# Moving a band's Q and K operands through device memory: one store and three loads each, where twelve SBUF-to-SBUF transfers each stood

**Trace summary.** One profiled execution on the slowest core, in us unless ns is written; L12 is line 12 of the kernel. 1 busy time (PEld: TensorE's weight loads), 2 busy tenths in 40 slices (PEclk: granted clock), 3 DMA queues, 4 the chain that ended last, 5 costly groups with the idle time before them and its releaser, 6 DMA issues.

```text
span 4445.9 us, 136686 instructions
## 1 busy us (share of the span) xinstructions
PE 4294.6 (97%) x53320; PEld 3080.7 (69%) x53320; DVE 3773.5 (85%) x7716; ACT 3657.7 (82%) x5377; POOL 3446.2 (78%) x4092
## 2 busy tenths in 40 slices
PE   3899999999999999999999999999999999999997
PEld 2577777777777777777767777767777777777775
DVE  4788888888888888888888888888888888888884
ACT  2788888888888888888888888888888888888884
POOL 0687887887887887887888888788788788788775
PEclk9899999999999999999999999999999999999998
DMA  3455555555555555555555555555555555555551
GB/s 78 125 138 142 139 138 143 137 138 141 138 138 140 140 139 138 140 139 140 139 139 138 141 140 137 140 141 137 142 139 137 143 136 139 141 138 138 140 135 47
DMA packets 593555, 600.06 MB, mean 135 GB/s; under 512 B 76558, under 2 KB 540560, under 8 KB 590352
## 3 DMA queue, kind: packets, MB, share of 16 engines
q1 hardware_dynamic: 592912, 591.32, 50.9%
HBM read 197.69 MB, written 135.40 MB: 75 GB/s over the span
## 4 chain that ended last, share of the span: by engine, by line
DVE 42%; PE 34%; issue 12%; POOL 11%; ACT 1%; SPq 1%; DMA 0%; POOLq 0%; DVEq 0%; ACTq 0%
PE ps L379 32%; DVE ln_u L735 8%; DVE ln_u L739 8%; POOL a_lo L1070 7%; DVE o_norm L844 6%; DVE ps L813 5%; POOL a_hi L1068 3%; DVE q_nat L780 2%; DVE recip L835 2%; DVE y L807 2%; DVE v_nat L794 2%; PE ps L426 2%; DVE o_lo L800 2%; DVE ln_u L732 1%; DVE maxima L819 1%
## 5 line engine op out<-in xcount | busy, mean ns | idle before, releaser
L1062 POOL TENSOR_TENSOR p_lo<-prob,p_hi 100x512 f16<-100x512 f32 x1024 | 1255.5, 1231 | 637.0 <-ACT p_hi L1001 637.0
L1000 ACT ACTIVATE prob<-ps 100x512 f32<-100x512 f32 x1024 | 612.7, 598 | 137.7 <-PE ps L379 136.3
L844 DVE TENSOR_TENSOR o_norm<-ps,recip 64x128 f32<-64x128 f32 x2048 | 591.3, 289 | 49.4
L1088 POOL TENSOR_TENSOR g_lo<-g,g_hi 128x512 f16<-128x512 f32 x512 | 594.8, 1162 | 41.0
L1001 ACT ACTIVATE p_hi<-ps 100x512 f16<-100x512 f32 x1024 | 616.3, 602 | 0.0
L379 PEld LDWEIGHTS ps<-v_win,p_hi 100*128 100x128 f16 x8192 | 484.1, 98 | 182.9 <-issue 15.8
L813 DVE TENSOR_REDUCE ps<-ps 128x8 f32<-128x800 f32 x512 | 509.3, 995 | 83.8 <-PE ps L379 79.7
L379 PE MATMUL ps<-w_hi,g_hi 128*128 128x256 f16 x2048 | 560.8, 274 | 0.0
L379 PE MATMUL ps<-w_lo,g_hi 128*128 128x256 f16 x2048 | 560.7, 274 | 0.0
L379 PE MATMUL ps<-w_hi,g_lo 128*128 128x256 f16 x2048 | 560.6, 274 | 0.0
L379 PE MATMUL ps<-v_win,p_hi 100*128 100x65 f16 x8192 | 515.6, 193 | 23.4 <-POOL p_lo L1062 15.8
(11 more groups left out here) (103 smaller groups left out, 11974.3 us busy)
## 6 DMA issues: line engine op xcount, KB each, us to landing
keys<-k_win SPq DMA_DIRECT2D x1536, 100.0 KB, 2.2
v_win<-v_rows SPq DMA_DIRECT2D x1024, 101.6 KB
queries<-q_nat SPq DMA_DIRECT2D x1536, 64.0 KB
v_rows<-v_nat SPq DMA_DIRECT2D x256, 260.0 KB, 5.4
xin<-in_x_dram SPq DMA_DIRECT2D x128, 512.0 KB, 4.5
out_dram<-y SPq DMA_DIRECT2D x256, 256.0 KB, 3.1
queries<-in_query_mask_dram SPq DMA_DIRECT2D x128, 160.0 KB
keys<-in_mlp_w_dram SPq DMA_DIRECT2D x2, 512.0 KB, 6.3
```

What stands on the lines that cost most here:

```text
L844: s = v.tensor_tensor(o_norm[r, c], av[r, :, HD * e:HD * e + HD], recip[c % 2][r].to_broadcast([NQ, PAIRS, HD]), ALU.mult)
L1000: act.activation(prob[b][0:NK], ps[0:NK, B_ST + b, :], ACT.Exp, scale=INV * INV).then_inc(prob_ready, 1)
L1062: pool.tensor_tensor(p_lo[b][0:NK], prob[b][0:NK], p_hi[b][0:NK], ALU.subtract).then_inc(p_lo_ready, 1)
L1088: pool.tensor_tensor(g_lo[:, m, :], g32[:, m, :], g_hi[:, m, :], ALU.subtract).then_inc(g_lo_ready, 1)
```

**Old kernel.**

| what | before |
|---|---|
| median time of 3 runs | 4446.93 us (4442.1 to 4447.7) |
| the profiled execution's own time | 4447.71 us |
| span of the profile | 4445.9 us, 136686 instructions |
| busy, share of the span | PE 97%, DVE 85%, ACT 82%, POOL 78%, PEld 69% |
| DMA queue q1 | 592912 packets, 591.32 MB, 50.9% of 16 engines |
| transfers a band: Q, K | 12 of 64.0 KB, 12 of 100.0 KB, and the query mask of 160.0 KB |

**Task.**

```python
def arsinh_norm(x, w, b):
    return w * jnp.arcsinh(x) + b

def na2d(x, qkv_w, qkv_b, proj_w, proj_b, num_heads=8, k=3):
    B, H, W, C = x.shape
    hd = C // num_heads
    q, kk, v = jnp.split(x @ qkv_w + qkv_b, 3, axis=-1)
    q = q.reshape(B, H, W, num_heads, hd) * hd ** (-0.5)
    ri, ci = nbr_idx(H, k)[:, None, :, None], nbr_idx(W, k)[None, :, None, :]
    nb_k = kk[:, ri, ci].reshape(B, H, W, k * k, num_heads, hd)   # 9 neighbours
    nb_v = v[:, ri, ci].reshape(B, H, W, k * k, num_heads, hd)
    attn = softmax(jnp.einsum('bijnd,bijmnd->bijnm', q, nb_k))
    return jnp.einsum('bijnm,bijmnd->bijnd', attn, nb_v).reshape(B, H, W, C) @ proj_w + proj_b

h1 = arsinh_norm(h, n1_w, n1_b)
h = h + na2d(h1, qkv_w, qkv_b, proj_w, proj_b)
h2 = arsinh_norm(h, n2_w, n2_b)
return h + gelu(h2 @ mlp_w1 + mlp_b1) @ mlp_w2 + mlp_b2
```

**Change tried.** Each step now stores `q_nat` of band t + 2 and `k_win` of band t + 1 whole to device memory, in one transfer each. Three loads each bring them back to the partitions where the score products want them, Q's at the start of the next step and K's later in the same step. The heads' order in `keys` becomes the order in which they lie in device memory. ScalarE and GpSimd, which write `q_nat` and `k_win`, now wait for the stores and no longer for the copies.

```diff
--- before.py
+++ after.py
@@ -51,7 +51,7 @@
 N_LOADS = 14 + 2 * PAIRS
 N_ZERO = 11
 V_BV, V_ALL = 1, 23
-Q_DMAS, K_DMAS, V_DMAS = 3 * HPG + 1, 3 * HPG, 2
+Q_DMAS, K_DMAS, V_DMAS = 4, 3, 2
 
 
 B_S, B_ST, B_AV = 3, 5, 7
@@ -113,6 +113,8 @@
     x_rows = x.rearrange("i r j c -> (i r j) c")
     out_rows = out.rearrange("i r j c -> (i r j) c")
     v_rows = nc.dram_tensor("v_rows", (V_ROWS, 2 * VROW), F16).ap()
+    q_rows = [nc.dram_tensor(f"q_rows{i}", (P, 2, HEADS // HPG * TILES * NQ), F16).ap() for i in range(2)]
+    k_rows = [nc.dram_tensor(f"k_rows{i}", (P, 2, HEADS // HPG * TILES * NK), F16).ap() for i in range(2)]
 
     with ExitStack() as ctx:
         def sb(name, shape, dt):
@@ -191,6 +193,7 @@
         w_in, pads_in, marks_in, x_in, v_out = sem("w_in"), sem("pads_in"), sem("marks_in"), sem("x_in"), sem("v_out")
         q_in = [sem("q_in0"), sem("q_in1")]
         k_in = [sem("k_in0"), sem("k_in1")]
+        q_out, k_out = sem("q_out"), sem("k_out")
         v_in = [sem("v_in0"), sem("v_in1")]
         y_out = [sem("y_out0"), sem("y_out1")]
         zeroed, setup_v, setup_pe, keys_zeroed = sem("zeroed"), sem("setup_v"), sem("setup_pe"), sem("keys_zeroed")
@@ -237,7 +240,7 @@
 
         def key_window(par, head, c):
 
-            at = (head * TILES + c) * NK
+            at = ((head % HPG * G + head // HPG) * TILES + c) * NK
             return keys[:, par, at:at + P]
 
         def query_tile(par, head, c):
@@ -292,28 +295,40 @@
 
                 sp.dma_start(xin[:], x_rows[bass.ds(t * TOK, TOK)].rearrange("(k p) c -> p k c", p=P)).then_inc(x_in, 16)
 
-            def place_queries(t, par, b):
+            def store_q(t, par):
 
                 sp.wait_ge(q_lo_ready, signals(t, G, G))
+                sp.wait_ge(q_in[par], landed(t - 2, Q_DMAS))
+                sp.dma_start(q_rows[par].rearrange("p l z -> p (l z)"), q_nat[par][:].rearrange("p l g c q -> p (l g c q)")
+                             ).then_inc(q_out, 16)
+
+            def load_q(t, par, b):
+
+                sp.wait_ge(q_out, signals(t, 16, 16))
                 sp.wait_ge(pe_st, signals(t - 2, TILES, TILES))
+                stored = q_rows[par].rearrange("(n d) l z -> d n l z", d=HD)
                 for part, lo in enumerate((0, 0, 1)):
-                    for n in range(HPG):
-                        sp.dma_start(queries[par][HD * part:HD * part + HD, n].rearrange("d g c q -> d (g c q)"),
-                                     q_nat[par][HD * n:HD * n + HD, lo].rearrange("d g c q -> d (g c q)")
-                                     ).then_inc(q_in[par], 16)
+                    sp.dma_start(queries[par][HD * part:HD * part + HD].rearrange("d n g c q -> d n (g c q)"),
+                                 stored[:, :, lo]).then_inc(q_in[par], 16)
                 sp.dma_start(queries[par][MASK0:MASK0 + 2 * WIN].rearrange("k n g c q -> k (n g c q)"),
                              query_mask_c[b]).then_inc(q_in[par], 16)
 
-            def place_keys(t, par):
+            def store_k(t, par):
 
                 sp.wait_ge(win_main, signals(t, 1, 1))
                 if has(t + 1):
                     sp.wait_ge(win_bottom, signals(t, 1, 1))
+                sp.wait_ge(k_in[par], landed(t - 2, K_DMAS))
+                sp.dma_start(k_rows[par].rearrange("p l z -> p (l z)"), k_win[par][:].rearrange("p l g c k -> p (l g c k)")
+                             ).then_inc(k_out, 16)
+
+            def load_k(t, par):
+
+                sp.wait_ge(k_out, signals(t, 16, 16))
+                stored = k_rows[par].rearrange("(n d) l z -> d n l z", d=HD)
                 for part, lo in enumerate((0, 1, 0)):
-                    for n in range(HPG):
-                        to = keys[HD * part:HD * part + HD, par, 0:HEADS * TILES * NK].rearrange("d (g n k) -> d g n k", g=G, n=HPG)
-                        sp.dma_start(to[:, :, n], k_win[par][HD * n:HD * n + HD, lo].rearrange("d g c k -> d g (c k)")
-                                     ).then_inc(k_in[par], 16)
+                    to = keys[HD * part:HD * part + HD, par, 0:HEADS * TILES * NK].rearrange("d (n z) -> d n z", n=HPG)
+                    sp.dma_start(to, stored[:, :, lo]).then_inc(k_in[par], 16)
 
             def store_v(t):
 
@@ -354,12 +369,15 @@
             def step(t, u):
                 par = u % 2
                 if has(t + 1):
-                    place_queries(t + 1, 1 - par, (t + 1) % BPI)
-                    place_keys(t + 1, 1 - par)
+                    load_q(t + 1, 1 - par, (t + 1) % BPI)
+                    store_k(t + 1, 1 - par)
                 if has(t + 4):
                     sp.wait_ge(pe_x, signals(t + 3, G, G))
                     load_x(t + 4)
+                if has(t + 1):
+                    load_k(t + 1, 1 - par)
                 if has(t + 2):
+                    store_q(t + 2, par)
                     store_v(t + 2)
                 if has(t - 2):
                     store_y(t - 2, 0)
@@ -951,7 +969,7 @@
             def q_high(t, par, g):
                 act.wait_ge(pe_q, signals(t, G, g + 1))
                 if g == 0:
-                    act.wait_ge(q_in[par], landed(t - 2, Q_DMAS))
+                    act.wait_ge(q_out, signals(t - 2, 16, 16))
                 act.activation(q_nat[par][:, 0, g].rearrange("p c q -> p (c q)"), ps[:, Q_BANK[g], :],
                                ACT.Identity, bias=bqk[:, g:g + 1]).then_inc(q_hi_ready, 1)
 
@@ -967,7 +985,7 @@
 
                 if lo == 0:
                     act.wait_ge(k_hi_ready, signals(t, G, G))
-                    act.wait_ge(k_in[par], landed(t - 2, K_DMAS))
+                    act.wait_ge(k_out, signals(t - 2, 16, 16))
                 else:
                     act.wait_ge(k_lo_ready, signals(t, G, G))
                 for g in range(G):
@@ -1105,7 +1123,7 @@
 
             def windows_top(t, par):
 
-                pool.wait_ge(k_in[par], landed(t - 2, K_DMAS))
+                pool.wait_ge(k_out, signals(t - 2, 16, 16))
                 for lo in range(2):
                     for g in range(G):
                         s = pool.tensor_copy(window_rows(par, lo, g)[:, :, 0], windows_of(TS - 1, lo, g))
```

**After the run.** Slower: a run takes 0.82% more time than it did.

| | before | after |
|---|---|---|
| median of 6 runs | 4446.27 us (4441.9 to 4447.7) | 4480.74 us (4478.32 to 4487.38) |
| span of the profile | 4445.9 us | 4485.6 us |
| PE idle in the span | 151.3 us (4445.9 - 4294.6) | 182.1 us (4485.6 - 4303.5) |

The changed kernel takes 1.0082 times as long (95% interval 1.0072 to 1.0093), some 34 us more. The profiled execution of the changed kernel was the slowest of its six (4487.38 us), so the two spans differ by more, 39.7 us. Lines of the changed kernel stand 15 to 18 higher in the listing: L397 is the helper of all matmuls (L379 before), L349 the V gathers (L334), L338 V's store (L323).

What follows compares the result with a forecast made beforehand. The prediction took VectorE and TensorE to bound the steady steps. Its terms summed to 0 us a band, with a few us at most from the pipeline's fill, giving 4448 us, range 4436 to 4530 us.

Steps and rivals of the forecast that it cites:

- the steady steps are bound by VectorE and TensorE: Steady steps: the chain that ended last is 42% DVE and 34% PE, SyncE's queue 1%, DMA 0%.
- SyncE's freed issue time gains nothing: SyncE's queue: eight issues replace 24 copies of Q and K; the freed time is not on the chain, so no direct gain.
- the 12 forecast: SyncE's queue: some 12 us of issue time freed in a step of some 33 us.
- K still lands in time: Next band's first scores: keys land near 2051.3, with 0.9 us to spare, against 4.7 us before.
- The estimate of 180 KB per us: DMA rate for K's store and loads, from 100 KB in 2.2 us and 512 KB in 4.5 us.
- x in the queue could make the keys late: x's load between K's store and loads: keys 1.4 us behind first scores, up to 4627 us; slower by any way 0.36.
- the V gathers have about the room they had: V gathers, issued from 2052.66: about the same room as before, as for Q's loads.
- The sum is 0 us a band: Whole steady step: no gain or loss a band; the pipeline's fill changes by a few us at most.
- the upper part of the range: Whole kernel: forecast 4448 us, range up to 4530 us; slower was given 0.36.

**Why the kernel became slower, and where the prediction missed it.**

The main cause: V's store to device memory, which the change doesn't touch, lands later, because bytes of x, K and Q (512, 1200 and 512 KB) are issued in one burst just ahead of it. Each of its two transfers took 5.4 us from issue to landing before and 9.1 after; the gathers of V's windows wait for it, and TensorE's loader waited for them 70.2 us in 103 times (3.7 us before). TensorE's idle time rose by 30.8 us in the profiled executions, and the kernel's median time by 34 us. With V's store issued ahead of Q's, and nothing else changed, V landed in 7.7 us and the kernel took 4447.33 us, that of before. With Q's store kept ahead and x's load moved behind V's store, which also let K's loads go out sooner, it landed in 6.0 us, and the kernel took 4445.4 us. With 512 KB of constants put ahead of V's store in the first of these it landed in 9.1 us again, and the kernel took 4510.21 us.

The Trainium skill, DMA: Bandwidth & Descriptors, section Queues, rings and completion order, says that each DMA engine takes the descriptors of one queue in ring order. These runs agree: one store of the same size lands in 6.0 to 9.1 us by what was put ahead of it.

Point by point:

- **That the steady steps are bound by VectorE and TensorE, and SyncE's freed issue time gains nothing: right.** The 24 copies took some 17.5 us of issue a step, the eight transfers take 3.6 us, so that 14 us came free and not the 12 forecast. The variants of the change in which V is in time took 4445.4 to 4449.0 us, with 1.0003 to 1.0008 times the time before. None was faster.
- **That K still lands in time, since its store and then its three loads fit before the next band's first scores: right, by other terms.** The prediction had 6.1 us for K's store and 8.3 us for its loads, and 0.9 us to spare. The store took 3.3 us and the loads 7.1, but in one step the loads went out only at 2026.73, since x's load stood ahead of them and waited until 2026.30 for TensorE's transposes. They landed about 2.9 us before the first scores (2034.9 against 2037.80). The estimate of 180 KB per us, taken from an old copy and x's load, was too low for the store.
- **That x in the queue could make the keys late and the kernel slower by up to 1.4 us a band: it didn't happen.** TensorE waited for keys 9.0 us in 2 times in the whole run (3.9 us in one before). The term was also sized low: 2.3 us for x is the difference of two landings (4.5 and 2.2), where 512 KB at 180 KB per us are 2.8. x's load did stand in the queue before K's loads, but what it helped to delay was V.
- **That the V gathers have about the room they had: wrong, and this is the step that failed.** The prediction looked at when the gathers could be issued and not at what they wait for, V's store, whose landing it put at no change. That the chain before had 0% DMA and 1% SyncE's queue showed that nothing waited there, not how near the wait was. Measured from the K product that TensorE makes early in the step, the gathers went out 2.3 us later. Before, the last one went out near 2058.4 and would have landed near 2061.7, if it took the 3.36 us that one took in a step of the changed kernel; the first product with the gathered windows started at 2063.60. That is 1.9 us of room by this estimate, less than the 2.3. It agrees with TensorE's own rows: the first product with the windows came 2.60 us after the next step's K product before (2061.00 to 2063.60), and 2.91 us after it in the changed kernel (2046.58 to 2049.49), 0.3 us later.
- **"The sum is 0 us a band": wrong by 0.27 us a band**, which over 128 bands makes about the 34 us. The measured time lay in the range, but that is luck: the upper part of the range was there for late keys, and the time was lost to late V windows. A slower kernel had been given 0.36, less than the 0.47 for one within 0.2%.
- **Where the lateness went.** 2.3 us a step of late gathers came to 0.27 us: most of it was covered by the room that V's gathers had.

Q alone through device memory took 4449.0 us with V's landing at 6.3 us, and K alone 4446.9 us with 7.6 us. So the loss is no property of the round trips: in the variants of the change V's landing costs nothing up to 7.7 us, and at 9.1 it does. The figure holds only where the queue has issue time to spare. With the old copies kept and 512 KB of constants stored ahead of V, V landed in 5.9 us and the kernel took 4466.3 us; there SyncE's issuing was 22% of the chain that ended last.

The old copies were harmless for V, and the traces give a plain reason: the queue needed about 0.73 us to issue each of them, so 24 copies were spread over 18 us and the engines were busy 0.55 of the time when V's store came, though x's 512 KB stood right ahead of it then too. The new loads of 400 KB go out in 1.46 us for all three, and the DMA engines' share was 1.05, 1.05 and 1.02 in the three windows of 3 us that follow.

What stays open: whether bytes loaded and bytes stored ahead of V delay it alike, how much of the gain from moving x's load came from its own bytes and how much from K's loads going out sooner, and why, with V ahead of Q and 512 KB of constants ahead of both, the gathers went out 0.3 us later still than in the changed kernel; that run's further 30 us agree with its steps, which were 0.21 us longer.

**What to carry to other kernels.**

When many small transfers become a few large ones, look at what is issued right behind them: the time that issuing took had kept the queue short, and a store on whose landing something waits can pay for the burst. Issue the transfer that others wait for first and the one with slack last; here a swap of two lines was worth 33 us. When a transfer's room is judged, count from the wait at the start of its own chain (here V's store), not from the issue of its last link.

**What the runs showed of the hardware that was not expected.**

- A transfer of V's store, always 260 KB of the same shape, took 5.4, 5.9, 6.0, 6.3, 7.6, 7.7 and 9.1 us to land (medians of the eight kernels), with only the other traffic and its place in the queue changed.
- Issue time on SyncE's queue did not go by the bytes: a store of 800 KB over 128 partitions took 0.35 us, one copy of 100 KB between SBUF partitions 0.60 us, and one gather of 101.6 KB 0.75 us. The kernel before spent 8.57 + 8.98 + 6.44 us of a step of about 33 us on issuing its copies of Q, its copies of K and its gathers.
- The DMA engines at full share (1.02 to 1.05) moved 210 to 315 GB/s in four windows of 3 us of the two kernels, by what was in the mix.
